# Local attention: one masked sum per score bank and one maximum instruction for four heads, in place of one fused instruction a head

### What does this kernel compute?

```python
qkv = h @ wqkv                                   # h: shifted tokens
q = l2norm(q) * qs; k = l2norm(k) * ksc
q, k = rotary_xpos(q, k)
# per window of 64 queries, 128 keys (own window and the one before)
sim = einsum('bhwid,bhwjd->bhwij', bq * 8, look_around(bk))
mask = (i < j) | (i > j + WINDOW) | (j == -1)
sim = where(mask, -finfo.max, sim)
attn = softmax(sim)
out = einsum('bhwij,bhwjd->bhwid', attn, look_around(bv))
x = x + merge_heads(out) @ wo
```

### What does the change do?

The fused instruction (mask added, maximum accumulated), issued once for each of the four heads of a step, is replaced by two additions, one for the two heads of a bank (128 x 256, the mask broadcast over the heads), and one maximum over the last axis of the four heads' masked scores in SBUF (128 x 4 x 128 to 128 x 4). PE is now released by the additions. The two score banks become one tensor of two banks.

```diff
-        p_score = [m.ps(f"p_score{z}", [P, 512]) for z in range(2)]
+        p_score = m.ps("p_score", [P, 2, 512])
...
                     if H >= 1:
-                        pe.wait_ge(max_done, 4 * H)
+                        pe.wait_ge(masked_done, H)
...
-                def maximum(H, c):
+                def masked(H):
                     i, hf = slot(H)
-                    if c == 0:
-                        dve.wait_ge(s_done, H + 1)
+                    dve.wait_ge(s_done, H + 1)
                     if H >= 2:
-                        dve.wait_ge(exp_done, 4 * H - 7 + c)
-                    z, rr = c % 2, c // 2
-                    nc.vector.tensor_tensor_reduce(ms[:, H % 2, c, :], p_score[z][:, rr * KW:(rr + 1) * KW],
-                                                   masks[:, 0 if i == 0 else 1, :], 1.0, -3e38, ALU.add, ALU.max,
-                                                   mx[:, H % 2, c:c + 1]).then_inc(max_done, 1)
+                        dve.wait_ge(exp_done, 4 * H - 4)
+                    mask = masks[:, 0 if i == 0 else 1, :].unsqueeze(1).to_broadcast([P, 2, KW])
+                    for z in range(2):
+                        last = nc.vector.tensor_tensor(ms[:, H % 2, z::2, :], p_score[:, z, 0:2 * KW].rearrange("q (r n) -> q r n", r=2),
+                                                       mask, ALU.add)
+                    last.then_inc(masked_done, 1)
+
+                def maximum(H):
+                    dve.wait_ge(masked_done, H + 1)
+                    nc.vector.tensor_reduce(mx[:, H % 2, :], ms[:, H % 2, :, :], AX_X, ALU.max).then_inc(max_done, 1)

                 def bias(H):
...
-                    dve.wait_ge(max_done, 4 * H + 4)
+                    dve.wait_ge(max_done, H + 1)
...
                     if is_score(g + 2):
-                        for c in range(4):
-                            maximum(g + 2, c)
+                        masked(g + 2)
+                        maximum(g + 2)
```

More of the change, by code:

```diff
@@ L1506, in local_attention @@
         s_done = m.sem("s_done")
+        masked_done = m.sem("masked_done")
         max_done = m.sem("max_done")
@@ L1628, in scores @@
                                 c0 = i * QT + e * WIN
-                                last = nc.tensor.matmul(p_score[z][e * WIN:(e + 1) * WIN, rr * KW:(rr + 1) * KW],
+                                last = nc.tensor.matmul(p_score[e * WIN:(e + 1) * WIN, z, rr * KW:(rr + 1) * KW],
                                                         q[rows, r, c0:c0 + WIN], k[rows, r, c0:c0 + KW], start=True, stop=True)
```

### What does the profiler show before the change?

The page is one execution under the profiler, slowest core; times in us unless marked ns, Lnnn a source line. Parts: engine busy times, 40 slices in busy tenths (PEclk is TensorE's granted clock), DMA queues, the critical chain, the costliest instruction groups (busy, mean ns, idle before and its releaser), DMA issues. The chain is left out here.

```text
span 2186.4 us, 41611 instructions
## 1 busy us (share of the span) xinstructions
PE 1907.6 (87%) x13692; PEld 1175.0 (54%) x13692; DVE 1735.1 (79%) x4333; ACT 1291.2 (59%) x2668; POOL 950.5 (43%) x875
## 2 busy tenths in 40 slices
PE   6968988976999999777999996899997978899986
PEld 3313333325777777445777772455554645555544
DVE  3649999965888888566888875799986969898866
ACT  4964444443666666513454453687876747877765
POOL 0359999933000000163444451455553435455435
PEclk9979999996999999986999998999999989999999
DMA  1022323212111120164022002443331023333300
GB/s 68 3 82 107 124 87 143 79 78 80 39 40 40 40 78 1 74 177 147 23 59 59 28 12 73 98 95 73 92 80 44 1 71 88 79 90 72 72 6 34
DMA packets 69108, 149.23 MB, mean 68 GB/s; under 512 B 13608, under 2 KB 22592, under 8 KB 66688
## 3 DMA queue, kind: packets, MB, share of 16 engines
q1 hardware_dynamic: 68896, 146.60, 23.1%
HBM read 81.66 MB, written 16.12 MB: 45 GB/s over the span
## 5 line engine op out<-in xcount | busy, mean ns | idle before, releaser
L552 DVE TENSOR_TENSOR_SCAN ms_st<-ms_ring,ms_inp 128x1024 f32<-128x1024 f32 x128 | 286.1, 2278 | 3.3 <-ACT ms_ring L508 1.1
L593 PE MATMUL ms_p_y<-ms_st,k_consts 128*128 128x512 f32 x512 | 251.2, 614 | 33.1 <-DVE ms_st L552 32.6
L1933 POOL TENSOR_TENSOR at_pr<-at_pr,at_rs 128x256 f32<-128x256 f32 x256 | 159.8, 644 | 259.5 <-DVE at_rs L1867 259.2
L1754 ACT ACTIVATE at_pr<-at_ms,at_nb,at_rnq 128x128 f32<-128x128 f32 x512 | 246.1, 484 | 37.4 <-DVE at_nb L1859 37.2
L830 ACT ACTIVATE mo_hid<-mo_p_up,b_gw 128x512 f32<-128x512 f32 x256 | 169.6, 692 | 131.2 <-PE mo_p_up L94 130.5
L508 ACT ACTIVATE ms_ring<-a_delta 128x1024 f32<-128x1024 f32 x128 | 131.5, 1028 | 170.0 <-DVE ms_st L552 170.0
L1311 ACT ACTIVATE ba_pT<-ba_p_t 128x512 f32<-128x512 f32 x240 | 133.1, 596 | 162.5 <-PE ba_p_t L1195 160.6
L1162 POOL TENSOR_SCALAR_AFFINE_SELECT ba_pT<-ba_pT 128x512 f32<-128x512 f32 x224 | 138.9, 637 | 169.0 <-ACT ba_pT L1311 167.8
L593 PEld LDWEIGHTS ms_p_y<-ms_st,k_consts 128*128 128x128 f32 x512 | 88.3, 189 | 194.0 <-DVE ms_st L552 124.0
L87 DVE TENSOR_TENSOR mo_hid_lo<-mo_hid,mo_hid_hi 128x512 fp32r<-128x512 f32 x256 | 173.5, 691 | 15.0 <-ACT mo_hid_hi L834 9.6
L1329 DVE CUSTOM_DVE_ANT_0 ba_dump<-ba_p_s,c_cm,ba_gmin 128x256 f32<-128x256 f32 x384 | 162.5, 479 | 22.3 <-PE ba_p_s L1177 21.1
(11 more groups left out here) (263 smaller groups left out, 5135.0 us busy)
## 6 DMA issues: line engine op xcount, KB each, us to landing
at_partner<-at_sent SPq DMA_DIRECT2D x512, 64.0 KB, 2.0
a_h<-B_scratch SPq DMA_DIRECT2D x32, 512.0 KB
ms_B_rest<-B_scratch SPq DMA_DIRECT2D x32, 512.0 KB, 4.0
mo_wb<-w_scratch SPq DMA_DIRECT2D x8, 2048.0 KB
at_v_mid<-at_v SPq DMA_DIRECT2D x24, 512.0 KB, 5.0
qk_scratch<-c_hi SPq DMA_DIRECT2D x32, 256.0 KB, 4.6
c_kst<-qk_scratch SPq DMA_DIRECT2D x16, 416.0 KB
c_qx<-qk_scratch SPq DMA_DIRECT2D x64, 104.0 KB
```

The lines of the kernel that those rows point to most:

```text
L552: nc.vector.tensor_tensor_scan(st[:, at % NT, :], ring[at % ND][:, :], inp[:, at % NI, :], 0.0, ALU.mult, ALU.add).then_inc(st_done, 1)
L593: last = nc.tensor.matmul(p_y[:, c, a, :], ident, st[:, at % NT, a * TILE:(a + 1) * TILE], start=False, stop=n == NS - 1)
L1754: nc.scalar.activation(pr[:, H % RP, c, :], ms[:, H % 2, c, :], ACT.Exp, bias=nb[:, H % 2, c:c + 1], scale=rnq[:, i, 4 * hf + c:4 * hf + c ...
L1933: nc.gpsimd.tensor_tensor(part, part, rs[:, H % 2, 2 * p:2 * p + 2].unsqueeze(2).to_broadcast([P, 2, QT]), ALU.mult).then_inc(pn_done, 1)
```

### What were the times without the change?

| | |
|---|---|
| time, median of 3 runs | 2189.86 us (2188.05 to 2190.46) |
| the profiled execution | 2188.09 us |
| its span | 2186.4 us |
| instructions | 41611 |
| busy over the span | PE 87%, DVE 79%, ACT 59%, PEld 54%, POOL 43% |
| busy in 1500 to 1550 us (inside the first attention) | PE 46.35, DVE 47.06, ACT 41.01, POOL 26.86 of 50 us |
| the changed instruction (L1850) | 512 times, mean 284 ns, 117.2 us busy |
| first and last start of L1850 | 1389.1 and 2080.3 us |

### What was expected?

DVE was taken as the fullest engine in the attentions, part of it waiting. Its +0.72 us a slot, 92 us unhidden, was half hidden, leaving about 0.35 us in the other slots: +22 us, 2211 us, range 2194 to 2238.

### What happened to the run time?

Change in run time: +0.81%.

The changed kernel takes 2206.45 us (2204.78 to 2211.29), against 2188.95 us (2185.69 to 2190.46) for the kernel before on the same chip: a ratio of 1.0081, 95% interval 1.0064 to 1.0099, or +17.5 us. The profiled execution has a span of 2209.6 us, 23.2 us longer than that of the kernel before; 4.1 us of this already stand ahead of the first masked sum (1393.2 us against 1389.1), in work that the change does not touch.

The account below looks back on a forecast made before the run.

Parts of the forecast that it names:

- DVE's busy share counted a wait as work: Inside the attentions, part of DVE's 47 of 50 us is the bias held by POOL's addition: median 848 ns, minimum 161.
- The reduction is not held: The one-SBUF-input reduction runs beside POOL; the rival, that POOL holds it too, had chance about 0.12, +65 to +90 us.
- DVE's own growth: Ahead of each bias, two additions (0.88 us), a reduction (0.69) and semaphore steps start it 1.68 us in, not 0.95: +0.72.
- the case that nothing hides it: DVE's added +0.72 us a slot would reach the end in full over 128 slots: 92 us.
- The way to a faster end: PSUM additions with a broadcast mask take 0.25 us each and release PE's next scores earlier: near 2183 us; faster 0.06.
- How much is hidden: Slots with bias waits of 0.69 us or more hide nearly all; the other half expose about 0.35 us each, 22 us.

### Why was the prediction right?

**The main cause.** Ahead of the bias of each of the 128 steps, DVE now works 0.55 us longer: two additions of 256 elements and one reduction of 512 put the bias 1.50 us after the first of them, where the four fused maxima put it after 0.95 us. With that delay alone added to the kernel before, by a dummy reduction ahead of the bias, the kernel took +15 us (11 to 19); the change took +17.5 us. What surrounds a score step H repeats every eight steps. In the five of eight steps (H mod 8 of 0, 1, 3, 4 and 6) where POOL's addition held the bias in at least 12 of 16 cases, the change cost nothing (-1.8 us, -3.9 to +0.4, with the change in those steps alone). With the change in the other three of eight alone the kernel took +22 us (17 to 27); split further, +12 us (8 to 16) with it in the 16 steps behind the residual sum alone (5) and +5.0 us (1.3 to 8.5) with it in the 32 of the other two kinds alone (2 and 7).

**DVE's busy share counted a wait as work: right.** The prediction took most of the 0.67 us mean of a four-element bias for a hold by POOL's addition, because the bias ended where the addition ended. After the change the bias starts later and still ends there (1515.31 and 1515.28 us), and its mean fell to 348 ns. The Trainium skill, SBUF — State Buffer, "Who interferes with whom", states that a DVE instruction with two SBUF inputs contends with a GpSimd instruction that reads SBUF, and that the one that comes second fully blocks. The traces agree: the bias lasts 161 ns at least and up to 1271 ns after the change.

**The reduction is not held: right.** It was given a chance of 0.12 that the reduction, which reads one SBUF input, would be held too and bring +65 us or more. All 128 reductions took 686 or 687 ns, also in the 91 cases where a POOL instruction ran beside them (one reduction from 1514.14 beside an addition from 1514.01 to 1515.28). The estimate for its length, 0.69 us from two shorter reductions at 1.04 ns an element, was met: from 256 elements (420 ns) to 512 (686 ns) each further one takes 1.04 ns again. The Trainium skill, VectorE: DVE Perf Modes, "The perf-mode tier table", has only the one-element-a-cycle mode for this operation; the trace agrees, with the same 1.04 ns for each further element up to 512.

**DVE's own growth: somewhat too high.** The prediction had +0.72 us a slot, the traces show +0.55. An addition of 256 elements takes 0.415 us and not 0.47, and the pair 0.74 and not 0.88, because the second starts about 0.33 us after the first. The bound for the case that nothing hides it is 128 x 0.55 = 70 us, not 92. The way to a faster end needed additions of 0.25 us and an earlier release of PE; they take 0.415, and PE's wait for the release stayed at 10.6 us.

**How much is hidden: near in size, by luck in part, and wrong in shape.** The prediction let half of the slots hide nearly everything and the other half pay about 0.35 us each, 22 us in all. Measured, five of eight slots pay nothing and the cost comes from three. The step that failed is the spreading of the median over the slots: whether a slot hides the delay depends on where POOL's addition lies against the bias, and that repeats every eight steps. Behind the residual sum of 1.38 us, POOL's addition is already over and the bias runs in 0.16 us, so the whole 0.54 us reaches ACT (1.73 us of idle time instead of 1.19). At the steps with H mod 8 of 2 the addition often begins only after the bias. At those of 7 the bias was held in 11 of 16 cases, and the growth there goes with PE's clock. The two errors, a delay taken too large and a share exposed with no regard to its place, partly cancelled: with the measured 0.55 us the same sum would have given 64 x (0.55 - 0.37) = 12 us, where 0.37 is the mean wait that the prediction had for the half that pays. Forecast were 22 us, measured 17.5.

**Slack elsewhere is not what hides it: shown.** The same 0.55 us placed behind the bias, where the hold is already spent, cost +38 us (34 to 43) instead of +15.

**PE's clock: not in the prediction.** The mean granted clock of the executions was 0.9502 before and 0.9480 after. By the slope within kernels, 1.1 us for each 0.001, about 2.4 of the 18.6 us between the means of all executions (17.5 between the medians of one comparison) go with the clock, and about 16 do not; this is an estimate, as no run set the clock. In the profiled execution of the changed kernel, with 0.945 the lowest of four, the part is larger: of 16.4 us between the biases, 5.4 lie at the steps with H mod 8 of 7, where the intervals grew with more time at the lower clock and shrank with less. With the change in the three exposed kinds of step alone the clock's part was larger too: +23.4 us between the means, of which about 8 went with a clock of 0.9428.

### What carries over to other kernels?

A tiny instruction with a long duration is a wait in disguise: read its minimum, compare its end with that of the other engine's instruction, and count the hidden room slot by slot, not by the mean or the median. Fewer instructions are not less time: 512 fused instructions started 0.21 us apart were cheaper than 256 additions and 128 reductions, since the fused form passes over each element once. Where work must be added to DVE, put it ahead of the instruction that the other engine holds (+15 us here) and not behind it (+38 us).

### What was not expected of the hardware?

Half a microsecond more of waiting in one step of eight cost more than itself in a profiled execution, and PE's clock went with it. With the change in the 16 steps behind the residual sum alone, the delays add up to 16 x 0.55 = 9 us, but the profiled execution was 15.7 us longer than before (over all executions of this kernel the difference was +12 us, 8 to 16, which does not exclude 9). In the changed kernel, in the slot after the residual sum, PE had idled 2.77 us, against 2.23 at the same place before, and the granted clock then fell. Windows of the changed kernel there (PEclk third from the end):

```profile
1538.00:1540.00 2.00, 2.00 (x5) 1.15 (x6) 0.67 (x2) 1.47 (x5) 0.68 (x1) 0.67 0.24 57
1540.00:1542.00 2.00, 2.00 (x20) 1.47 (x20) 0.78 (x2) 1.43 (x3) 0.00 (x0) 0.50 0.00 0
```

0.50 is the lower of the two levels, 1.2 GHz. At the same place of the kernel before the clock stayed at 1.00:

```profile
1530.00:1532.00 2.00, 0.84 (x3) 0.49 (x3) 1.92 (x10) 1.97 (x4) 1.93 (x3) 1.00 0.46 113
1532.00:1534.00 2.00, 2.00 (x25) 1.49 (x23) 0.33 (x1) 1.74 (x6) 0.00 (x0) 1.00 0.03 7
```

Between the first and the last bias of each attention, the profiled executions hold 8 stretches of lower clock before, 9 after, and 6 with the change in the five covered kinds of step, but 14 with the change in steps 2, 5 and 7 and 15 with the change in step 5 alone (counted in windows of 2 us). Why the kernels with the change in few steps lost more clock than the one with the change in all is not settled.
